# Moving the first key and query projections into a feed-forward stage's tail, with a new layout of the attention's buffers and a last store in halves

**Profile.** How to read it: one execution, slowest core, us unless ns; L and a number is a source line. 1 busy time by engine, 2 the same in 40 slices (tenths; PEclk the granted TensorE clock), 3 DMA queues, 4 the chain that set the end, 5 groups by cost and what they waited for, 6 DMA issues and landing times.

```text
span 1504.2 us, 25617 instructions
## 1 busy us (share of the span) xinstructions
PE 1423.6 (95%) x8912; PEld 1267.3 (84%) x8912; DVE 1054.9 (70%) x2368; ACT 906.9 (60%) x1881; POOL 786.7 (52%) x701
## 2 busy tenths in 40 slices
PE   6899999799999999999999999999999986999997
PEld 4688887588999899899989998999899975788886
DVE  6576776777767777777677767767776785665664
ACT  3544443577767766777777667776776653544432
POOL 4656354356555555555555555555555533754542
PEclk9899999799999999999999999999999999999999
DMA  4000001000000000000000000000000020000000
GB/s 165 1 1 1 1 1 49 22 8 15 9 8 10 13 8 8 15 8 8 15 1 8 22 1 8 22 1 8 8 1 2 1 110 1 0 15 1 15 15 14
DMA packets 11406, 23.40 MB, mean 16 GB/s; under 512 B 912, under 2 KB 5008, under 8 KB 11152
## 3 DMA queue, kind: packets, MB, share of 16 engines
q1 hardware_dynamic: 11280, 21.78, 4.3%
HBM read 19.68 MB, written 2.10 MB: 14 GB/s over the span
## 4 chain that ended last, share of the span: by engine, by line
PE 84%; DVE 10%; issue 3%; ACT 1%; POOL 1%; DMA 0%; DVEq 0%; POOLq 0%; ACTq 0%
PE ps L1243 25%; PE ps L1245 24%; PE ps L1244 24%; PE ps L1565 9%; DVE ps L1173 2%; DVE pT_l L295 1%; DVE mixed L992 1%; DVE hid L982 1%; PE ps L1256 1%; DVE stats L842 1%; POOL um_l L295 0%; DVE xn L861 0%; DVE hid L969 0%; DVE part_sum L956 0%; DMA x_sb<-x_in 0%
## 5 line engine op out<-in xcount | busy, mean ns | idle before, releaser
L571 POOL TENSOR_SCALAR probs<-probs,inv_sum 128x128 f32<-128x128 f32 (+7 forms) x256 | 213.2, 833 | 384.6 <-DVE inv_sum L1129 384.5
L1173 DVE CUSTOM_DVE_ANT_0 ps<-ps,causal 128x128 f32<-128x128 f32 (+7 forms) x256 | 195.1, 762 | 212.2 <-PE ps L1245 210.5
L789 ACT ACTIVATE probs<-ps,neg_max 128x128 f32<-128x128 f32 (+7 forms) x256 | 189.1, 739 | 74.6 <-DVE neg_max L1173 74.5
L295 POOL TENSOR_TENSOR hid_l<-hid,hid_h 128x512 fp32r<-128x512 f32 x80 | 107.6, 1345 | 182.6 <-ACT hid_h L654 182.6
L295 DVE TENSOR_TENSOR pT_l<-ps,pT_h 128x512 fp32r<-128x512 f32 (+3 forms) x384 | 200.9, 550 | 2.2 <-ACT pT_h L768 1.9
L560 POOL TENSOR_TENSOR rot_sin<-swapped,rope 128x512 f32<-128x512 f32 x128 | 165.2, 1290 | 61.2 <-ACT swapped L745 58.4
L768 ACT ACTIVATE pT_h<-ps 128x512 fp32r<-128x512 f32 (+3 forms) x384 | 174.2, 490 | 37.8 <-PE ps L1565 35.3
L1565 PE MATMUL ps<-ident,probs 128*128 128x128 f32 x1152 | 170.5, 275 | 22.7 <-DVE pT_l L295 19.4
L1244 PE MATMUL ps<-pT_l,v_h 128*128 128x256 f32 (+1 forms) x640 | 179.7, 281 | 0.0
L1245 PE MATMUL ps<-pT_h,v_l 128*128 128x256 f32 (+1 forms) x640 | 179.5, 281 | 0.0
L1243 PE MATMUL ps<-pT_h,v_h 128*128 128x256 f32 (+1 forms) x640 | 178.3, 279 | 0.8 <-DVE oA_l L295 0.8
(11 more groups left out here) (184 smaller groups left out, 4169.0 us busy)
## 6 DMA issues: line engine op xcount, KB each, us to landing
w_raw<-attn_w SPq DMA_DIRECT2D x32, 256.0 KB, 2.6
w_in<-ffn_w SPq DMA_DIRECT2D x12, 576.0 KB, 8.7
x_sb<-x_in SPq DMA_DIRECT2D x4, 512.0 KB, 5.5
out<-x_sb SPq DMA_DIRECT2D x4, 512.0 KB, 2.9
rope<-rope_w SPq DMA_DIRECT2D x1, 1024.0 KB, 6.6
w_in<-ffn_w SPq DMA_DIRECT2D x2, 264.0 KB, 4.9
spread<-expand_w SPq DMA_DIRECT2D x2, 256.0 KB, 7.8
```

The lines of the kernel that those rows point to most:

```text
L295: return eng.tensor_tensor(dst, src, high.bitcast(F32), ALU.subtract)
L571: pool.tensor_scalar(probs[s % 4][:, 0:n], probs[s % 4][:, 0:n], inv_sum[:, s % 4:s % 4 + 1], 1.0, ALU.mult, ALU.mult).then_inc(probs_read ...
L789: act.activation(probs[t % 4][:, 0:a * n].rearrange("p (a n) -> p a n", a=a), view, ACT.Exp, bias=neg_max[:, t % 4:t % 4 + 1], scale=-1.0, ...
L1173: dve.tensor_tensor_reduce(out=view, in0=view, in1=causal[:, SEQ - a * n:].rearrange("p (a n) -> p a n", a=a), scale=-SCALE, scalar=HUGE, ...
```

**Starting point.**

- time, median of three runs (us): 1508.43 (1506.5 to 1511.03)
- the profiled execution: its own time, its span (us): 1506.33, 1504.2
- mean granted TensorE clock, share of full speed: 0.985
- busy, share of the span: PE, PEld: 95%, 84%
- busy, share of the span: DVE, ACT, POOL: 70%, 60%, 52%
- chain that ended last: PE, DVE, issue: 84%, 10%, 3%
- a load of 256 KB (`w_raw`), issue to landing (us): 2.6
- a store of 512 KB (`out`), issue to landing (us): 2.9

**Reference program.**

```python
x = x + 0.5 * _L0_ffn_ref(_layernorm(x), gate_w, w_up, w_gate, w_down, up_A, up_B, gate_A, gate_B, down_A, down_B)
x = x + _L0_attn_ref(_layernorm(x), wq, wk, wv, wo)
x = x + 0.5 * _L0_ffn_ref(_layernorm(x), gate_w, w_up, w_gate, w_down, up_A, up_B, gate_A, gate_B, down_A, down_B)

# _L0_ffn_ref, xt the normed tokens (2048, 256), hidden size H = 704
gate_logits = einsum('bsd,ed->bse', x, gate_w)
topw, sel = jax.lax.top_k(gate_logits, 2)
topw = softmax(topw, axis=1)
for e in range(8):
    c = sum(where(sel == e, topw, 0.0), axis=1)
    lo_up = 2.0 * (xt @ up_A[e].T @ up_B[e].T)
    lo_gate = 2.0 * (xt @ gate_A[e].T @ gate_B[e].T)
    h_e = silu(xt @ w_up.T + lo_up) * (xt @ w_gate.T + lo_gate)
    mixed_h += c[:, None] * h_e
    lora_down += 2.0 * (c[:, None] * h_e @ down_A[e].T @ down_B[e].T)
out = mixed_h @ w_down.T + lora_down

# _L0_attn_ref
q, k, v = (einsum('bsd,dnh->bsnh', x, w) for w in (wq, wk, wv))
q, k = llama_rope(q) / sqrt(128), llama_rope(k)
probs = softmax(where(causal, einsum('bqnh,bknh->bnqk', q, k), -1e30))
out = einsum('bqnh,nhd->bqd', einsum('bnqk,bknh->bqnh', probs, v), wo)
```

**Patch.** The tail block of the last chunk of the first feed-forward stage now holds projection 0, ahead of the low-rank products of j = 1. Projections 1 and 2 follow ahead of the tail's `down_a`, projection 3 ahead of `down_b`; their banks are 0, 2, 3 and 1. The splits of the key and query weights and parts of the rotation move into the tail's queues of VectorE and ScalarE, and the rotation of projection 0 has its low part on GpSimd. GpSimd's layer norm step for the last chunk now comes after two sine products and the low part, ahead of the other two sine products. The buffers of the attention and of the feed-forward stage have a new layout in SBUF. In the last chunk of the second feed-forward stage, `down` of the block before the tail moves behind the tail's last low-rank products. The last 512 rows go out in two stores of 256 rows, each after its own update of x. The diff, cut to its core:

```diff
@@ -75,6 +75,7 @@
 LOGIT_BANKS = [U, G, D2, U]
 TURNED_BANKS = [D1, D1, D1, OUT0]
 T_BANK, PV_BANK = 4, 6
+FIRST_PROJECTIONS = [U, S0, S1, G]
...
@@ -140,13 +141,20 @@
         with ExitStack() as st:
             w_in = sbuf(st, "w_in", [P, FFN_COLS])
         with ExitStack() as st:
+
+            sbuf(st, "before_expand", [P, 2 * FFN_COLS + CT * D + TILES * 12])
+            expand_raw = sbuf(st, "expand_raw", [P, EX_COLS])
+        with ExitStack() as st:
...
             xn = sbuf(st, "xn", [P, CT, D])
-            spread = sbuf(st, "spread", [P, 2, 4, CHUNK])
+            top8 = sbuf(st, "top8", [P, TILES, 8])
+            top_f = sbuf(st, "top_f", [P, TILES, 2])
+            route = sbuf(st, "route", [P, TILES, 2])
             w_h = sbuf(st, "w_h", [P, FFN_COLS], F32R)
...
         with ExitStack() as st:
 
+
+
             rope = sbuf(st, "rope", [P, 2, SEQ])
-            w_raw = [sbuf(st, f"w_raw{i}", [P, 512]) for i in range(3)]
-            wa_h = {k: sbuf(st, f"w{k}_h", [P, 2, 256], F32R) for k in "vkq"}
-            wa_l = {k: sbuf(st, f"w{k}_l", [P, 2, 256], F32R) for k in "vkq"}
+            w_raw = [sbuf(st, f"w_raw{i}", [P, 512]) for i in range(2)]
+            wa_h, wa_l = {}, {}
+            for k in "kq":
+                wa_h[k] = sbuf(st, f"w{k}_h", [P, 2, 256], F32R)
+                wa_l[k] = sbuf(st, f"w{k}_l", [P, 2, 256], F32R)
             swapped = sbuf(st, "swapped", [P, 512])
+            rot_sin = sbuf(st, "rot_sin", [P, 512])
+            wa_h["v"] = sbuf(st, "wv_h", [P, 2, 256], F32R)
+            wa_l["v"] = sbuf(st, "wv_l", [P, 2, 256], F32R)
+            sbuf(st, "tail_gap", [P, FFN_COLS - 7 * 1024])
+            w_raw.append(sbuf(st, "w_raw2", [P, 512]))
             rot = sbuf(st, "rot", [P, 2, 512])
-            rot_sin = sbuf(st, "rot_sin", [P, 512])
-            qT_h = sbuf(st, "qT_h", [P, 2, SEQ], F32R)
-            qT_l = sbuf(st, "qT_l", [P, 2, SEQ], F32R)
-            kT_h = sbuf(st, "kT_h", [P, 2, SEQ], F32R)
-            kT_l = sbuf(st, "kT_l", [P, 2, SEQ], F32R)
...
@@ -200,6 +213,12 @@
             neg_max = sbuf(st, "neg_max", [P, 4])
             row_sum = sbuf(st, "row_sum", [P, 4])
             inv_sum = sbuf(st, "inv_sum", [P, 4])
+
+
+        with ExitStack() as st:
+
+            sbuf(st, "before_v", [P, FFN_COLS + 1536 + 8 * SEQ + 1024 + 2 * SEQ])
...
@@ -301,16 +320,17 @@
         def rope_low_part(eng, index, u, k):
 
             eng.wait_ge(proj_high, index + 1)
-            h, l = ((kT_h, kT_l), (qT_h, qT_l))[k % 2]
+            h, l = ((k_h, k_l), (q_h, q_l))[k % 2]
             cols = slice(512 * (k // 2), 512 * (k // 2) + 512)
-            low(eng, l[:, u % 2, cols], rot[:, k % 2], h[:, u % 2, cols]).then_inc(proj_ready, 1)
-
-        def xn_of(c):
-
-            return spread[:, 0, 0:2].rearrange("p a (b d) -> p (a b) d", d=D) if c % 2 else xn
-
-        expand_raw = spread[:, 1, 3, :]
-
+            low(eng, l[u % 2][:, cols], rot[:, k % 2], h[u % 2][:, cols]).then_inc(proj_ready, 1)
+
+        def xn_of(c, f):
+            if c % 2 == 0:
+                return xn
+            if f == 0:
+                return spread[:, 0, 0:2].rearrange("p a (b d) -> p (a b) d", d=D)
+
+            return xn_odd
 
         xn_last = probs[3][:].rearrange("p (a d) -> p a d", a=CT)
...
@@ -450,6 +470,7 @@
             load(0, "k")
             load(0, "q")
             sp.dma_start(rope[:], rope_w).then_inc(rope_loaded, 16)
+            sp.wait_ge(xn_turned, KT * (2 * CHUNKS - 1))
             load(0, "v")
             sp.wait_ge(wa_ready["v"], 1)
             load(0, "o")
@@ -463,10 +484,15 @@
             load_ffn()
             sp.wait_ge(scores_done, STEPS * PAIRS)
             load_expand()
-            with sp.Fori(0, CHUNKS) as c:
-                sp.wait_ge(x_updated, 2 * c + (2 * CHUNKS + 2))
+            for c in range(CHUNKS - 1):
+                sp.wait_ge(x_updated, 2 * (CHUNKS + c) + 2)
                 sp.dma_start(out_view[c], chunk_tiles(c)).then_inc(stored, 16)
-            sp.wait_ge(stored, 16 * CHUNKS)
+            for half in range(2):
+                tiles = slice(CT // 2 * half, CT // 2 * half + CT // 2)
+                sp.wait_ge(x_updated, 2 * (2 * CHUNKS - 1) + half + 1)
+                sp.dma_start(out_view[CHUNKS - 1][:, tiles, :], x_sb[:, TILES - CT + CT // 2 * half:TILES - CT // 2 + CT // 2 * half, :])\
+                    .then_inc(stored, 16)
+            sp.wait_ge(stored, 16 * (CHUNKS + 1))
 
...
@@ -586,10 +612,12 @@
 
             ffn(0)
             pool.wait_ge(rope_loaded, 16)
-            for k in range(4):
-                rope_sin(k, k // 2)
-                if k == 1:
-                    layer_norm(2 * CHUNKS - 1)
+            rope_sin(0, 0)
+            rope_low_part(pool, 0, 0, 0)
+            rope_sin(1, 0)
+            layer_norm(2 * CHUNKS - 1)
+            rope_sin(2, 1)
+            rope_sin(3, 1)
 
             attention(0, True, False)
...
@@ -682,7 +710,13 @@
                         silu(g, m, 1)
                         hid_high_part(g, m, 0)
                     else:
+                        if f == 0 and not ahead:
+                            split_pair("k", 0)
                         hid_high_part(g, m, 0)
+                        if f == 0 and not ahead:
+                            split_pair("q", 0)
+                            act.wait_ge(mixed_used, stage(g, FULL))
+                            swap_halves(0, FIRST_PROJECTIONS[0])
                         silu(g, m, 1)
                     if ahead and m == 1:
                         keep_spread(g + 1, EX_M1, SPREAD_BANKS)
@@ -698,6 +732,9 @@
                     if c > 0 and m == 0:
                         dm_high_part(g - 1)
                     mixed_high_part(g, m)
+                if not ahead and f == 0:
+                    act.activation(table_scratch[:], minus_half[:, 0:1], ACT.Exp)
+                    swap_halves(1, FIRST_PROJECTIONS[1])
                 if not ahead:
                     dm_high_part(g)
...
@@ -810,19 +847,12 @@
 
             ffn(0)
 
-            act.activation(table_scratch[:], minus_half[:, 0:1], ACT.Exp)
-
-            act.wait_ge(out_done, 2 * CHUNKS)
-            for kind in "kq":
-                split_pair(kind, 0)
-
-            swap_halves(0, 0)
-            swap_halves(1, 1)
-            split_pair("v", 0)
             rope_high(0, 0, 0)
             rope_high(1, 0, 1)
-            swap_halves(2, 2)
-            swap_halves(3, 3)
+            swap_halves(2, FIRST_PROJECTIONS[2])
+            act.wait_ge(out_done, 2 * CHUNKS)
+            split_pair("v", 0)
+            swap_halves(3, FIRST_PROJECTIONS[3])
             attention(0, True, False)
             for p in range(1, PAIRS - 1):
...
@@ -1053,6 +1083,11 @@
                         mask_low_rank(g + 1, UM_UP_STEP)
                     if m == FULL:
                         tail_hid_low(g, 0)
+                    if m == FULL and f == 0 and not ahead:
+                        for kind in "kq":
+                            split_pair(kind, 0)
+                        dve.wait_ge(rope_loaded, 16)
+                        rope_cos(0, 0, FIRST_PROJECTIONS[0])
                     weigh_gate(g, m, 1)
                     hidden(g, m, 1)
                     if c > 0 and m == 0:
@@ -1065,10 +1100,17 @@
                         tail_hid_low(g, 1)
                         tail_mixed_low(g)
                 if not ahead:
+                    if f == 0:
+                        rope_cos(1, 1, FIRST_PROJECTIONS[1])
                     for j in range(2):
                         dm_part(g, j)
                     dm_sum(g)
+                    if f == 0:
+                        rope_sum(0, 0)
                     dm_low_part(g)
+                    if f == 0:
+                        rope_sum(1, 1)
+                        rope_cos(2, 2, FIRST_PROJECTIONS[2])
                     update_x(g, c)
 
...
@@ -1213,20 +1255,9 @@
                             norm_early(2 * CHUNKS + c, c, t - STEPS)
 
             ffn(0)
-            for kind in "kq":
-                split_pair(kind, 0)
-
-            dve.wait_ge(rope_loaded, 16)
-            rope_cos(0, 0, 0)
-            rope_cos(1, 1, 1)
-            dve.wait_ge(x_updated, 2 * CHUNKS)
+            rope_low_part(dve, 1, 0, 1)
+            rope_cos(3, 3, FIRST_PROJECTIONS[3])
             layer_norm_stats(2 * CHUNKS - 1, CHUNKS - 1)
-            rope_sum(0, 0)
-            rope_low_part(dve, 0, 0, 0)
-            rope_sum(1, 1)
-            rope_cos(2, 2, 2)
-            rope_low_part(dve, 1, 0, 1)
-            rope_cos(3, 3, 3)
             split_pair("v", 0)
             layer_norm(2 * CHUNKS - 1, CHUNKS - 1, dst=xn_last)
...
@@ -1279,6 +1310,29 @@
                         ins = pe.transpose(ps[:, TURNED_BANKS[c], at:at + EXPERTS], logitsT(c)[:, P * tt:P * tt + P],
                                            ident[0:EXPERTS, 0:EXPERTS])
                 ins.then_inc(logits_ready, 1)
+
+            bank_user = {}
...
```

(102 more changed lines are left out.)

**Outcome.** Change in run time: -0.36%.

The kernel after takes 1503.36 us (median of 13 runs, 1501.95 to 1506.57); the kernel before, beside it, 1508.72 us. The ratio is 0.9964, with a 95% interval of 0.9953 to 0.9976: 5.4 us less. The profiled executions have spans of 1500.0 and 1504.2 us.

A forecast was written before the change was run, and what follows sets the result against it. TensorE nearly always busy, but seams between stages bound by short VectorE and ScalarE chains. 2.5 + 2.5 + 0.3 = 5.3 us off 1508.4, and a little for the clock: 1502.6 us, range 1498.5 to 1507.

The forecast's parts named there:

- the front: First seam, projections pulled into the first stage's tail: first scores near 274 instead of 280.12 us, of which 2.5 us is kept.
- the moved `down`: Last stage: 2.8 us of down products behind the last low-rank products fill the 2.58 us wait, 2.5 us gained.
- the store: End of the kernel: the last store has 256 KB instead of 512 KB, 0.3 us gained and perhaps a little more.
- the clock: TensorE: its clock falls less often where idle time goes, a little gained beyond the 5.3 us.
- the comparison of swap 3 with swap 3: Start of attention: swap 3 starts near 279.7 against 281.99 us, and the projection in step 0 needs its bank.
- the way up to it: First stage's tail up to the scores: last down_b some 2.5 us later, first scores near 274 instead of 280.12 us.
- The tail's chain: First stage's tail: projection 0 lengthens the way to the last silu by 1.45 us, its half swap by some 0.5 us.
- the waits that were to be filled: First seam, TensorE: projections 1 and 2 fill the 2.6 us wait, projection 3 the 1.4 us one; the 1.54 us wait goes.
- The way to the other side: Tail queues of VectorE and ScalarE delay the chain, some 5 us, GpSimd's order adds 2 us: 1511 us; slower: 0.05.

**Why the prediction came out right in its total and wrong in a step.**

**Total.** Forecast were 1502.6 us, 5.8 us less than before: 2.5 at the front, 2.5 for the moved `down`, 0.3 for the store and the rest for the clock. Measured were 1503.36 us and 5.4 us less (ratio 0.9964, 0.9953 to 0.9976). The total is right, but the term of the front is not there and others made up for it; that they did so to within half a microsecond is luck.

**Main cause of the measured outcome.** It is the end of the last feed-forward stage. With the moved `down` and the two half stores alone, and nothing of the front, the kernel took 1503.88 us against 1510.1 us, the same ratio of 0.9964 (0.9950 to 0.9978; what the front and the layout add cannot be told within that). With only the moved `down` put back into the kernel after, the kernel took 1507.64 us, a ratio of 0.9985 (0.9971 to 1.0000). In the stages of the profiled executions, the end gave 3.5 of the 4.2 us between before and after.

**Step that failed: the front seam gives 2.5 us.** The prediction had the projections in the first tail bring the first scores forward from 280.12 to some 274 us, had swap 3 (ScalarE's half swap that frees the bank of projection 3) start near 279.7 us, and kept 2.5 us. The first scores did start at 275.62 us, but from the tail's first `hid_h` to the row maximum of step 1 it took 33.09 us instead of 32.75 us: 0.3 us more, not 2.5 less. The step that has this wrong is the comparison of swap 3 with swap 3; the way up to it was mis-sized as well.

- The projection in step 0 did not wait for swap 3 before the change. The prediction set swap 3 at 279.7 us against 281.99 us before, and took the difference as gained because that projection needs its bank. In the kernel before, the projection wrote bank 1, which held projection 1; it started at 280.82 us, right behind the first scores, while swap 3 was still to come. The change puts projection 3 into bank 1. A swap 3 at 279.7 us, with its two halves of 0.59 us, would have let the projection start at 280.9 us: no earlier than before. So the term had no source. No run gave projection 3 another bank alone.
- Swap 3 came later than forecast. GpSimd's layer norm power stood ahead of sine product 2, and it waited 6.07 us for statistics that VectorE took after the last update of x. That update ended 6.0 us later than before (274.96 against 268.94 us), as VectorE's sum of rotation 1 stood ahead of it and waited 2.57 us for a sine product. So swap 3 began at 281.14 us, and TensorE waited 5.9 us for the bank: the scores of step 1 came at 286.67 us, against 285.42 us before. With sine product 2 put ahead of the power, and nothing else changed, that wait was 1.5 us and the seam took 29.92 us, 3.2 us less than in the kernel after and 2.8 us less than in the one before. Its 1501.07 us (ratio to before 0.9936, 0.9912 to 0.9961) are the median of four runs. So the front part has a gain, and the order of GpSimd's queue held it back.
- The tail's chain grew by more, and the waits were filled by less. The prediction allowed 1.45 us for projection 0 and 0.5 us for the swap ahead of the silu. From the tail's `hid_h` of j = 0 to that of j = 1, 4.17 us became 7.94 us (255.87 to 263.81). TensorE first waited 1.0 us for `wk_l`, whose split stands behind the tail's own low part on VectorE, and VectorE's product of 64x512 took 1.26 us instead of 0.68 us while GpSimd made its sine product. The last `down_b` ended 3.4 us later than before, where 2.5 us was forecast, and the first scores came at 275.62 us, not 274. Of the waits that were to be filled, those for `hid_h` and `wk_l` were still 0.9 and 1.0 us, and the one for `dm_l` was 1.4 us as before: projection 3 ran ahead of it, and VectorE's and ScalarE's chain to `dm_l` had grown too.

**Step with the right mechanism and the wrong size: the moved `down`.** The prediction said that 2.8 us of products would fill a wait of 2.58 us. The products are twelve, 0.12 us apart, so 1.4 us, and the wait fell to 1.19 us: a gain of 1.35 us, not 2.5. They have 256 columns; 2.8 us is what twelve of 512 columns take, 0.23 us apart.

**What made up for it.** First, the clock: `down_b` ran at full speed after the change and at half before, 1.23 us of the chain, where the prediction had only "a little". In part this is luck, as the clock was not full in every execution with this order (below). Second, the store: 0.90 us where 0.3 was forecast (from the last update of x to the end 2.57 to 2.64 us in all four kernels with halves, 3.54 and 3.56 us in the two without), since the first half leaves before the last update and the second has 256 KB, which lands in 2.2 us (2.9 us for 512 KB). The Trainium skill, "DMA: Bandwidth & Descriptors", section "Anatomy of one DMA — SWDGE (gpsimd) path", splits a transfer's time into a constant part of about 2 us and one that grows with the bytes; it describes another issue path than this kernel's, and these two landings agree with it in kind, as half the bytes took off only 0.7 us. Third, the layout: 1.4 us less in the attention, which the prediction did not have at all. With the layout alone the kernel took 1509.58 us against 1510.1 us (0.9981 to 1.0010), so the stage is shown and its worth in time is not.

**The way to the other side.** The prediction priced a slower end by the same two mechanisms, delayed tail queues and GpSimd's order, at 1511 us. Both came true, but at the first seam together they ate what the filled waits gave and 0.3 us more, and the end of the last stage kept its gain.

**The clock as a part of the result.** Of the profiled executions with `down` moved, two had `down_b` at the full clock and one at half, with the same order and the same waits of 1.19 and 2.2 us; those with `down` in its old place had it at half, all three. So the moved `down` doesn't ensure the full clock, and three executions against three don't show that it makes it more likely. The Trainium skill, "TensorE: Matmul & The Clock Gate", section "What's actually happening", has the rate set by how busy TensorE has been of late; the fall from full to half at the end of the 4.0 us wait ahead of the first scores (0.80 between 274.5 and 275.0 us, 0.50 behind it) agrees with that.

**What to carry to other kernels.**

When work is pulled forward across a seam, follow each engine's queue to the first instruction that waits for something of the old stage: whatever stands behind it comes no earlier, and here one small instruction in GpSimd's queue cost 3.2 us of the seam. When a step is said to come earlier because what it waits for does, look in the kernel before whether it waited for that at all; other banks can bring a wait that was not there. Price a filled wait by the work that fills it, in the very shape that fills it. Cut the profiled spans into stages between instructions that both kernels have; a total that comes out as forecast can hide one term that failed and others that were missing or too small.

**What the runs showed of the hardware.**

- The last `down_b`, twelve products, cost the chain 1.2 us more at half the clock than at the full one.
- At the start it went the other way. Where TensorE's matmuls went from 0.43 to 0.23 us apart some 2 us earlier, the first 50 us took 2 to 4 us longer, and four VectorE instructions of 128x256 took 4.95 instead of 2.67 us with GpSimd's products right behind each other. That the one brings the other is read from the order in the traces; no run shows it.
- Other addresses of the attention's buffers in SBUF, with the order of work unchanged but for one later load, took a pair of heads from 119.03 to 118.86 us, and about alike in each of the four kernels with the new layout; the cause is open.
- A VectorE product of 64x512 took 1.26 us beside a running GpSimd product, and 0.68 us in the kernel before, where GpSimd stood idle.
